# Constants and second value stores on another queue, feed-forward weights block by block in paced pieces

**Profiler page.** One profiled execution on the slowest core, in us unless ns is written; L12 is line 12 of the kernel. 1 busy time (PEld: TensorE's weight loads), 2 busy tenths in 40 slices (PEclk: granted clock), 3 DMA queues, 4 the chain that ended last, 5 costly groups with the idle time before them and its releaser, 6 DMA issues.

```text
span 5138.3 us, 90475 instructions; the slowest of 8 cores (5073.5 to 5138.3 us)
## 1 busy us (share of the span) xinstructions
PE 4700.2 (91%) x34944; PEld 2679.8 (52%) x34944; DVE 1264.8 (25%) x2424; ACT 2606.1 (51%) x2481; POOL 149.2 (3%) x206
## 2 busy tenths in 40 slices
PE   0899999899999999999699999889999889999797
PEld 0444444345555555555366665556665556665433
DVE  2555563003333333333120000210000210000300
ACT  1222220004444444444588887768887768887200
POOL 0000000000000000000000000000000000000011
PEclk9999999899999999999899999999999999999898
DMA  9545545934545554544736564646564645563795
GB/s 185 167 152 156 154 150 116 235 81 121 133 121 126 125 130 120 132 124 118 163 89 127 108 124 105 139 99 134 99 131 93 147 99 127 106 130 71 151 162 95
DMA packets 334682, 660.44 MB, mean 129 GB/s; under 512 B 64891, under 2 KB 247163, under 8 KB 303355
## 3 DMA queue, kind: packets, MB, share of 16 engines
q1 hardware_dynamic: 305181, 436.53, 28.7%
q0 software_dynamic: 29088, 218.12, 26.9%
HBM read 707.88 MB, written 131.22 MB: 163 GB/s over the span
## 4 chain that ended last, share of the span: by engine, by line
PE 81%; DMA 12%; DVE 2%; another core or an unknown queue 1%; issue 1%; ACT 1%; SPq 0%; POOL 0%; DVEq 0%; ACTq 0%; POOLq 0%
PE pO L347 17%; PE pF L310 17%; PE st L332 16%; PE pF L405 14%; PE st L270 9%; PE st L297 4%; DMA Wf<-wff 3%; PE st L283 2%; DMA out<-fo 2%; DMA xh<-x_full 2%; DMA x1c<-out 2%; DMA out<-xs 1%; PE pF L251 1%; DMA kb<-k_d 1%
## 5 line engine op out<-in xcount | busy, mean ns | idle before, releaser
L528 ACT ACTIVATE PT<-st,shift_b 128x1024 bf16<-128x1024 f32 x2048 | 2262.3, 1113 | 1040.6 <-PE st L332 1040.3
L347 PEld LDWEIGHTS pO<-vb,PT 128*128 128x128 bf16 x16384 | 1099.9, 98 | 515.7 <-issue 58.4
L347 PE MATMUL pO<-vb,PT 128*128 128x129 bf16 x16384 | 1271.3, 220 | 8.5 <-DVE xs L766 2.3
L332 PE MATMUL st<-qb,kb 128*128 128x512 bf16 x4096 | 1224.5, 381 | 53.7 <-DMA kb<-k_d 39.8
L405 PE MATMUL pF<-Wf,xn2T 128*128 128x512 bf16 x4096 | 1148.4, 383 | 95.9 <-DMA Wf<-wff 76.9
L310 PE MATMUL pF<-slot,Wq 128*128 128x512 bf16 x4096 | 1035.8, 379 | 0.0
L405 PEld LDWEIGHTS pF<-Wf,xn2T 128*128 128x128 bf16 x4096 | 394.7, 99 | 549.6 <-issue 123.2
L310 PEld LDWEIGHTS pF<-slot,Wq 128*128 128x128 bf16 x4096 | 380.0, 98 | 366.8
L775 DVE COPY fo<-pF 128x512 f32<-128x512 f32 x128 | 88.5, 691 | 1746.5 <-PE pF L412 1663.9
L332 PEld LDWEIGHTS st<-qb,kb 128*128 128x128 bf16 x4096 | 342.2, 98 | 225.6 <-issue 64.4
L270 PE MATMUL st<-ring,Wk 128*128 128x512 bf16 x2048 | 454.3, 380 | 0.0
(11 more groups left out here) (61 smaller groups left out, 1672.2 us busy)
## 6 DMA issues: line engine op xcount, KB each, us to landing
Wf<-wff POOLq DMA_DIRECT2D x32, 4096.0 KB, 30.7
xh<-x_full SPq DMA_DIRECT2D x60, 1024.0 KB, 7.9
vb<-v_d SPq DMA_DIRECT2D x32, 1040.0 KB, 8.8
xnT_d<-ring SPq DMA_DIRECT2D x16, 2048.0 KB, 8.8
Wq<-wq POOLq DMA_DIRECT2D x32, 1024.0 KB, 9.4
slot<-xnT_d SPq DMA_DIRECT2D x16, 2048.0 KB, 18.2
tab<-cs_q SPq DMA_DIRECT2D x128, 256.0 KB, 3.5
tab<-ss_q SPq DMA_DIRECT2D x128, 256.0 KB, 4.4
```

The source lines that it names most:

```text
L332: mm = t.matmul(st[p % 2][:, c * 512:(c + 1) * 512], keys[:, (2 * p + c) * 128:(2 * p + c + 1) * 128], qb[u % 2][:], start=True, stop=True)
L347: mm = t.matmul(pOt[b][:, 0:129], PT[G % NPT][:, c * 512 + b * 128:c * 512 + b * 128 + 128], vb[kk % 2][:, 2 * p + c, 0:129], start=(p == ...
L528: s.activation(PT[G % NPT][:], st[p % 2][:], AF.Exp, scale=1.0 / math.sqrt(128.0), bias=shift_b[:, 0:1]).then_inc(s_exp, 1)
```

**Old kernel.**

- times, three runs: 5,114.59, 5,371.38 and 5,802.27 us (median 5,371.38)
- profiled execution: 5,139.88 us; span of the slowest core 5,138.3 us
- TensorE busy: 4,700.2 us (91%), mean granted clock 0.973
- ScalarE, VectorE, GpSimd busy: 51%, 25%, 3%
- chain that ended last: TensorE 81%, DMA 12%, others 7%

**Reference program.**

```python
x = x + attention(layernorm(x))        # x: (4, 4096, 4096)
x = x + ffn(layernorm(x))

def attention(x):                      # EMBED 4096, H 32, KV 8, D 128
    q, k, v = x @ wq + bq, x @ wk + bk, x @ wv + bv
    q, k = rope(q), rope(k)            # k and v repeated 4 times over heads
    return softmax(q @ k.T / sqrt(128)) @ v

def ffn(x):                            # x seen as (8, 2048, 4096)
    A, B = einsum(gate, lora_A), einsum(gate, lora_B)
    return x @ kernel + bias + (x @ A.T) @ B.T + (x @ A_shared.T) @ B_shared.T
```

**Patch.** The six constants, and the bias of the second values, are asked for on ScalarE's queue at the start; the bias has a place of its own, so the wait for it goes. In stage A2 ScalarE's queue takes the value stores, in place of SyncE's. The groups of a tile go block by block to the end; before, those of blocks 6 and 7 alternated. Each block's weights are asked for in eight pieces. Where attention still runs, each piece waits for a step of it: block w from step 64 (w - 1) + 49 on, one piece per 7 steps (block 0: from step -14, one per 5), counted from the start of tile 1. In the tail all eight are asked for at once, when the block two before is done.

```diff
 def ffn_group(g):
-    return divmod(g, 4) if g < 24 else (6 + g % 2, (g - 24) // 2)
+    return divmod(g, 4)
 def ffn_last(tt, c):
-    return NFG * tt + 26 + 2 * c
+    return NFG * tt + 29 + c
...
-    bv2 = at("bv2", [128, 512], F32, RB + 70 * K1)
+    bv2 = at("bv2", [128, 512], F32, RB + 72 * K1 + 512 + 3 * 1056)
...
     def pe_f(t, i):
-            if (g < 24 and c == 0) or g in (24, 25):
-                t.wait_ge(s_wf[w % 2], 16 * (w // 2 + 1))
+            if c == 0:
+                t.wait_ge(s_wf[w % 2], 128 * (w // 2 + 1))
...
     def act_stage_a(s):
-        s.wait_ge(s_cst, 16 * 6)
+        s.dma_start(idb[:], id_bf[:, :]).then_inc(s_cst, 16)
+        s.dma_start(bk_sb[:], bkT[:, :]).then_inc(s_cst, 16)
+        s.dma_start(bv1[:], bv[0:1, 0:512].to_broadcast([128, 512])).then_inc(s_cst, 16)
+        s.dma_start(bv2[:], bv[0:1, 512:1024].to_broadcast([128, 512])).then_inc(s_cst, 16)
+        s.dma_start(bq_sb[:], bqT[:, :]).then_inc(s_cst, 16)
+        s.dma_start(gate_b[:], gate[0:1, :].to_broadcast([128, NL])).then_inc(s_cst, 16)
+        s.dma_start(bf_sb[:], bff[:, :]).then_inc(s_cst, 16)
+        s.wait_ge(s_cst, 16 * 7)
...
+    def act_stage_a2(s):
+        for a in range(32, 64):
+            vstore(s, a)
...
     def dve_vevict(v, a):
-        if a == 32:
-            v.wait_ge(s_bv, 16)
...
     def sp_stage_a(y):
-        y.dma_start(idb[:], id_bf[:, :]).then_inc(s_cst, 16)
         for k in range(7):
             sp_xload(y, k)
-        y.dma_start(bq_sb[:], bqT[:, :]).then_inc(s_cst, 16)
-        y.dma_start(bk_sb[:], bkT[:, :]).then_inc(s_cst, 16)
-        y.dma_start(gate_b[:], gate[0:1, :].to_broadcast([128, NL])).then_inc(s_cst, 16)
-        y.dma_start(bv1[:], bv[0:1, 0:512].to_broadcast([128, 512])).then_inc(s_cst, 16)
-        y.dma_start(bf_sb[:], bff[:, :]).then_inc(s_cst, 16)
         sp_xload(y, 7)
...
-        y.wait_ge(s_os[1], 16 * 21)
-        y.wait_ge(s_os[2], 16 * 21)
-        y.dma_start(bv2[:], bv[0:1, 512:1024].to_broadcast([128, 512])).then_inc(s_bv, 16)
         sp_slot(y, 2)
         sp_slot(y, 3)
         for a in range(32):
-            if a >= 1:
-                sp_vstore(y, 32 + a - 1)
...
-    def pool_wf(g, w):
-        tt, fb = divmod(w, 8)
-        if w < 2:
+    def wf_step(w, k):
+        return 5 * k - 14 if w == 0 else SG0 + 64 * (w - 1) + 1 + 7 * k
+    def pool_wf(g, w, k):
+        if k == 0 and w < 2:
             g.wait_ge(s_q, 4 * H)
-        elif fb < 2:
-            g.wait_ge(s_f, NFG * tt - 1 + fb)
-        else:
-            g.wait_ge(s_f, NFG * tt + 4 * (fb - 1))
-        g.dma_start(Wf[w % 2][:].rearrange("p e q -> p (e q)"), wff[fb]).then_inc(s_wf[w % 2], 16)
+        elif k == 0:
+            g.wait_ge(s_f, 4 * (w - 1))
+        if wf_step(w, k) < 1536:
+            g.wait_ge(s_qk, 16 * H + wf_step(w, k))
+        g.dma_start(Wf[w % 2][:, 4 * k:4 * k + 4, :].rearrange("p e q -> p (e q)"),
+                    wff[w % 8][:, 2048 * k:2048 * k + 2048]).then_inc(s_wf[w % 2], 16)
...
     def pool_program(g):
-        pool_wf(g, 0)
-        pool_wf(g, 1)
-        for f in range(NFG * NT):
+        for sg in range(-16, 1536):
+            for w in range(25):
+                for k in range(8):
+                    if wf_step(w, k) == sg:
+                        pool_wf(g, w, k)
+            for f in range(ffn_done(sg - 2), ffn_done(sg - 1)):
+                pool_out(g, f)
+        for k in range(8):
+            if wf_step(24, k) >= 1536:
+                pool_wf(g, 24, k)
+        for f in range(ffn_done(1534), NFG * NT):
             pool_out(g, f)
-            tt, n = divmod(f, NFG)
-            if n % 4 == 3 and n < 24:
-                pool_wf(g, 8 * tt + n // 4 + 2)
-            if n >= 30 and tt < 3:
-                pool_wf(g, 8 * (tt + 1) + n - 30)
+            if f % 4 == 3 and f // 4 + 2 < 8 * NT:
+                for k in range(8):
+                    pool_wf(g, f // 4 + 2, k)
```

More of the change, by code:

```diff
@@ L190, in build_program @@
     s_tk = sem("tk")
-    s_bv = sem("bv")
     s_v, s_ve = sem("v"), sem("ve")
@@ L254, in pe_stage_a @@
     def pe_stage_a(t):
-        t.wait_ge(s_cst, 16 * 6)
+        t.wait_ge(s_cst, 16 * 7)
         for j in range(4):
@@ L685, in dve_stage_a @@
         on.then_inc(s_one, 1)
-        v.wait_ge(s_cst, 16 * 6)
+        v.wait_ge(s_cst, 16 * 7)
         for j in range(5):
@@ L876, in sp_tabk, with vstore @@
         y.dma_start(tabK[:, 1, :], ss_k[:, n * 512:(n + 1) * 512]).then_inc(s_tk, 16)
-    def sp_vstore(y, a):
+    def vstore(q, a):
         if a < 32:
@@ L886, in sp_vstore @@
         pos = 4 * n + order(n)[1][tc]
-        y.wait_ge(s_ve, a + 1)
-        y.dma_start(v_d[h0:h0 + 4, :, pos, :].rearrange("h p d -> p h d"),
+        q.wait_ge(s_ve, a + 1)
+        q.dma_start(v_d[h0:h0 + 4, :, pos, :].rearrange("h p d -> p h d"),
                     osv[a % 3][:]).then_inc(s_ov[a % 3], 16)
@@ L980, in sp_stage_a @@
                     sp_xload(y, k)
-            sp_vstore(y, 4 * n)
-            sp_vstore(y, 4 * n + 1)
+            vstore(y, 4 * n)
+            vstore(y, 4 * n + 1)
             for k in (nx + 6, nx + 7):
@@ L985, in sp_stage_a @@
                     sp_xload(y, k)
-            sp_vstore(y, 4 * n + 2)
+            vstore(y, 4 * n + 2)
             if n == NG - 1:
@@ L991, in sp_stage_a @@
                 sp_spill(y, 2 * n + 3)
-            sp_vstore(y, 4 * n + 3)
+            vstore(y, 4 * n + 3)
             nx += 8
-        y.wait_ge(s_os[1], 16 * 21)
-        y.wait_ge(s_os[2], 16 * 21)
-        y.dma_start(bv2[:], bv[0:1, 512:1024].to_broadcast([128, 512])).then_inc(s_bv, 16)
         sp_slot(y, 2)
@@ L1005, in sp_stage_a @@
                 y.wait_ge(s_os[0], 16 * 22)
+                y.wait_ge(s_os[1], 16 * 21)
+                y.wait_ge(s_os[2], 16 * 21)
                 for i in range(3):
@@ L1011, in sp_stage_a @@
                 sp_tab(y, 0)
-        sp_vstore(y, 63)
         y.wait_ge(s_ve, 64)
@@ L1219, in _ @@
             act_stage_a(s)
+            act_stage_a2(s)
             act_stage_b(s)
```

**After the run.** Faster: a run takes 3.3% less time than it did.

The changed kernel is faster: the ratio to the kernel before is 0.967 (95% interval 0.964 to 0.971), with the shortest runs at 4,966.5 us against 5,113.3 us. The profiled execution took 4,966.67 us against 5,139.88.

The account below looks back on a forecast made before the run. The prediction took the kernel to be bound by TensorE (91% of the span), so only its idle time could be saved: 35 + 13 + 35 + 28 + 55 + 47 = 213 us off 5,140 gives 4,925 us, range 4,850 to 5,010.

Parts of the forecast that it names:

- Feed-forward under attention: Weights in pieces spread over a block would save 35 us of key load wait, 28 of Wf waits, 55 for xn2T.
- Constants on a queue of their own: At the start, constants on ScalarE's queue would land near 30 us, not 59.4, so statistics begin earlier: 35 us saved.
- Second value stores on ScalarE's queue: In the second value pass, early bias and stores not behind slot loads would remove the evicted-value wait: 13 us saved.
- Tail: Block 24's weights come before attention ends, and the last block no longer holds up the one before: 47 us saved.
- The feared loss: Last pieces 10 us late in 25 paced blocks, six tail loads 10 us longer: about 310 us lost, near 5,240.

**Why the prediction was right in its time and wrong in two of its parts.**

The forecast was 4,925 us, 4,850 to 5,010, faster with a chance of 0.90; the kernel took 4,966.5 us. The range held, and the largest part of the sum was right in its mechanism. That the total came as near as it did is in part luck: of the 213 us counted, 71 ahead of the queries and in the tail did not come, and 31 came under attention that were not counted.

**Main cause.** The gain is the removal of TensorE's waits in the three tiles that carry feed-forward work under attention. The waits for the key load (39.8 us), for the normalized rows of the second layernorm (xn2T, 77.6) and for weights at the tile ends (three of about 10) fell to 0.3, 4.3 and none; of the 173.2 us between the two profiled executions, 148.7 lie between the first query matmul and the end of attention. Two edits share it. With the eight paced pieces joined to one transfer per block, and nothing else changed, the shortest run took 5,041.7 us, 75 more, and the xn2T waits were back at 66 to 75 us. With the last two blocks of a tile alternating again and the pieces kept, four cores took about 73 us more, and the weight waits were back at 76 us, 49.5 of them in the tail. The time ahead of the queries differs from run to run by more than 20 us, so the two edits are compared better from the first query matmul to the end (medians of the cores of one execution each):

| weights | last two blocks of a tile | us |
|---|---|---|
| whole blocks | alternating (before) | 3,971 |
| whole blocks | one after the other | 3,891 |
| pieces, paced but around the tile ends | alternating, four cores | 3,907 |
| pieces, paced | one after the other (after) | 3,809 |

The order alone saves 80 us, the pieces alone 64, both 162.

**Feed-forward under attention: mechanism right, size too small.** The forecast counted 35 us for the key load, 28 for the weights and 55 for xn2T there, 118 in all; 148.7 were measured. The first two came as 39.5 and 29.8. The xn2T waits were taken to shrink by 55 of 77.6 us; they shrank by 73. The forecast also left out the clock: around the stalls TensorE was granted 0.85 to 0.91 of full speed (it changes between levels of 1.2 and 2.4 GHz), 0.97 on average over these tiles, and 1.00 on average once the stalls were gone, worth 15.8 us of busy time.

**Constants on a queue of their own: the failed step.** The forecast counted 35 us saved. Its first half held: the statistics began at 40 us in place of 69, since the last constant landed after 35.5 us in place of 59.4. But earlier statistics also released the first value weights (4 MB) earlier, at 59.1 us in place of 87.9, and the x load that the first key matmul waits for now ran beside them and took 39.9 us; its counterpart before, asked for when they had landed, took 10.3. The share of DMA in the first 145 us was 0.89 before and 0.93 after: there was hardly room. The first key matmul came some 10 us earlier, the last about 5, and the first query matmul not at all. With constants and value stores put back alone, the kernel took 4,962.1 us, and the last key matmul came no later (852 against 857 us, medians): this half of the change is worth nothing. With the value weights and the loads of two slots held back, the kernel took 4,947.7 us: the first key matmul came at 107 us, 26 earlier, the next x load took 27 us, and 9 of the 26 us were left at the last key matmul. The step that failed was to take a wait off the chain and count its whole length, although the loads behind it would move in time and meet others. The Trainium skill says in "DMA: Bandwidth & Descriptors", section "Issuing engines are not separate DMA queues", that transfers started by different engines run on the same 16 DMA engines and interleave. The traces agree (a 39.9 us load beside the value weights), but with a limit: the constants did land 24 us sooner in a queue without the large loads ahead of them.

**Second value stores on ScalarE's queue: wrong.** The forecast took the 13.2 us wait for evicted values to go; it measured 16.7 us, and the second value pass, from the last key matmul to the first query matmul, took 287.5 us in place of 280.4 (medians; 279.6 with constants and stores put back). The bias was there in time, but a store took 44.2 us to land on its new queue, while six loads of 2 MB into the slots were under way on the other; on the old queue the slowest had taken 32.5. With the loads of two slots held back until the first of these stores had landed, the stores asked for ahead of them took 6.9 and 6.0 us, and one asked for 13.5 us behind them 39.6. So the step that failed is the same: the stores left the line behind the slot loads, but still met them on the way.

**Tail: mis-sized.** The forecast counted 47 us, 23.6 at its start and about as much at its end; 24.0 were measured. Up to the first matmul of the tile's first weight block the tail became 11.7 us shorter (58.7 to 47.0): the weights no longer hold TensorE up, but the last six pieces of that block were asked for at once as attention ended, the last attention store took 18.3 us beside them (4.4 before), and the layernorm started later for it. The last two blocks took 18.5 us less (94.6 to 76.1), because the last no longer holds up the one before it. The six blocks between, bound by DMA (share 0.93 after), took 6.2 us more on these two cores (213.0 to 219.2); on the median core they took 1 us less, so that is within the spread of the cores. The Trainium skill, in "DMA: Bandwidth & Descriptors", section "Measured (HBM→SBUF, 128 partitions, SWDGE, issued from GpSimd)", asks for transfers of 1 MiB or more. By that rule the 512 KB pieces are too small. The tail does not show it: a block there took 33.7 to 34.4 us with pieces and 32.9 to 33.6 with whole blocks, but 32.9 to 34.3 in the kernel before, which moved whole blocks too. The attention stretch speaks against it: there the whole blocks cost 81 us (medians).

**The feared loss did not come.** Pieces that land late were priced at 10 us per block. No wait of TensorE for a piece shows in the trace; half of the pieces landed within 8.0 us. Nor did the blocks in the tail take longer on the median core.

**What to carry to other kernels.**

Where a large prefetch and a smaller load on the critical path share the DMA engines, cut the prefetch into pieces and tie each to a step of the consumer: that was worth 75 us here though it moved no byte less. In the tail, where DMA is the limit and the pieces were asked for all at once, it made no difference that can be told from the spread of the cores (340 us with pieces, 342 with whole blocks). When two buffers are both in use to the end of a loop, look at what that does to the first load of the next one. And before counting a wait as saved, ask which transfers the earlier event will release, and whether the stretch has room for them.

**What was not expected of the hardware.**

- A load of 2,048 KB that took 13.0 us beside paced 512 KB pieces took 33.4 us when one 4 MB transfer had been asked for 3.5 us before it on another queue.
- A value store of 130 KB took 44.2 us on a queue that held only such stores, while six 2 MB loads were under way on another; half of the stores on that queue landed within 6.6 us. The length of the own queue does not explain it: the first store on it, with none ahead, had already taken 34.9 us. With part of the loads held back, two stores ahead of them took 6.9 and 6.0 us and one behind them 39.6.
- 15.8 us of the gain came as shorter busy time: with the same matmuls, TensorE's mean granted clock under attention rose from 0.97 to 1.00 when its stalls of 10 to 40 us went.
